# Full attention of a two-layer block: scores in five single PSUM banks, projection units in a bank of their own, head norms of four units at once

**Profiler page.** One profiled execution on the slowest core, in us unless ns is written; L12 is line 12 of the kernel. 1 busy time (PEld: TensorE's weight loads), 2 busy tenths in 40 slices (PEclk: granted clock), 3 DMA queues, 4 the chain that ended last, 5 costly groups with the idle time before them and its releaser, 6 DMA issues.

```text
span 1735.7 us, 19362 instructions; the slowest of 8 cores (1713.3 to 1735.7 us)
## 1 busy us (share of the span) xinstructions
PE 1273.7 (73%) x6537; PEld 539.0 (31%) x6648; DVE 1167.8 (67%) x1892; ACT 1111.2 (64%) x1214; POOL 177.5 (10%) x267
## 2 busy tenths in 40 slices
PE   0047868776777775459999888687888888876884
PEld 0012223222222331224334555465333333312231
DVE  8899979999999899466877121375444443427775
ACT  1278459998998989353442222453777777787881
POOL 2000012111111000002310000132100000000000
PEclk9998989999999896789999888756999999989997
DMA  8265355545665673494544788432111111131233
GB/s 191 73 156 105 61 94 122 143 114 127 138 170 124 137 186 98 132 250 120 108 70 140 194 236 225 114 53 54 38 21 26 20 24 25 25 73 55 97 116 109
DMA packets 156875, 189.38 MB, mean 109 GB/s; under 512 B 113338, under 2 KB 114202, under 8 KB 152522
## 3 DMA queue, kind: packets, MB, share of 16 engines
q1 hardware_dynamic: 138202, 115.06, 24.3%
q0 software_dynamic: 18576, 73.07, 20.3%
HBM read 158.10 MB, written 51.05 MB: 121 GB/s over the span
## 4 chain that ended last, share of the span: by engine, by line
PE 33%; DVE 31%; ACT 16%; issue 9%; DMA 8%; SPq 1%; POOLq 0%; DVEq 0%; ACTq 0%; POOL 0%; another core or an unknown queue 0%
PE PS L1738 6%; PE PS L2186 6%; PE PS L2223 4%; PE PS L2206 4%; DMA g<-xs 3%; DVE cs L1288 3%; DVE vt L1261 3%; ACT pt L2309 2%; PE PS L1541 2%; DMA rnx<-rnd 2%; ACT wgu L2309 2%; DVE ang L1249 2%; DVE vt L1269 2%; DVE cs L1291 2%; DVE qa L462 2%
## 5 line engine op out<-in xcount | busy, mean ns | idle before, releaser
L2309 ACT ACTIVATE wgu<-PS,negb 128x1024 bf16<-128x1024 f32 (+2 forms) x128 | 122.4, 986 | 36.1 <-PE PS L2206 35.9
L1156 ACT ACTIVATE trig<-ang 128x2048 bf16<-128x2048 int16 x64 | 122.0, 1906 | 29.4 <-DVE ang L1249 27.7
L2309 ACT ACTIVATE pt<-PS,negb 128x1024 bf16<-128x1024 f32 (+2 forms) x128 | 121.3, 978 | 30.2 <-PE PS L2206 29.9
L981 PE MATMUL PS<-xn_fm,wz 128*128 128x512 bf16 x503 | 120.2, 392 | 18.2 <-POOLq L134 8.6
L2186 PE MATMUL PS<-RQ,wgu 128*128 128x512 bf16 x500 | 127.5, 398 | 7.9 <-DMA RQ<-wgu 7.2
L1169 ACT ACTIVATE sq<-cs 128x2052 bf16<-128x2052 bf16 x64 | 121.8, 1903 | 5.0 <-DVE cs L1295 5.0
L1056 PE MATMUL PS<-sq,heads 128*32 128x256 bf16 x512 | 44.6, 302 | 104.5 <-ACT sq L1169 104.1
L1738 PE MATMUL PS<-xn_fm,wgu 128*128 128x512 bf16 x504 | 117.7, 385 | 0.6 <-issue 0.2
L2206 PE MATMUL PS<-RK,RV 64*128 64x512 bf16 (+3 forms) x640 | 88.9, 354 | 37.1 <-ACT pt L2309 15.0
L994 PE MATMUL PS<-zr,wz 128*128 128x512 bf16 x252 | 96.8, 535 | 5.9 <-ACT zr L1121 5.5
L683 PE MATMUL PS<-wqT,xq_t 128*128 128x512 bf16 x250 | 70.4, 428 | 33.9 <-DMA xq_t<-xq_st 33.3
(11 more groups left out here) (321 smaller groups left out, 2835.2 us busy)
## 6 DMA issues: line engine op xcount, KB each, us to landing
wz<-l_wz POOLq DMA_DIRECT2D x32, 384.0 KB, 6.7
wgu<-l_we POOLq DMA_DIRECT2D x12, 1024.0 KB, 11.3
we_bf<-wgu SPq DMA_DIRECT2D x12, 1024.0 KB, 9.0
xt<-x SPq DMA_DIRECT2D x8, 1024.0 KB, 6.5
wgu<-l_wproj POOLq DMA_DIRECT2D x32, 256.0 KB
RQ<-x SPq DMA_DIRECT2D x16, 512.0 KB, 4.0
out<-RQ SPq DMA_DIRECT2D x16, 512.0 KB, 2.9
xs<-c_zero SPq DMA_DIRECT2D x15, 512.0 KB, 8.4
```

What stands on the lines that cost most here:

```text
L981: mm = te.matmul(P[:, s * 512:(s + 1) * 512], wz[n % 3][:, dc * 128:(dc + 1) * 128], xn_fm[:, dc * T + h * W + s * 512:dc * T + h * W + s ...
L1156: sc.activation(K.trig[k][:], part, AF.Sin, bias=0.0, scale=TWO_PI / TURN)._wait_ge(S.ang_v, s + 1).then_inc(S.trig)
L2309: sc.activation(K.pt[n % NPT][:, 0:width], PS[:, o:o + width], AF.Exp, bias=K.negb2[:, 2 * p + r:2 * p + r + 1], scale=0.125)._wait_ge(S.s ...
```

**Timings so far.**

| | before |
|---|---|
| median of 3 runs | 1738.99 us (1731.76 to 1803.33) |
| profiled execution | 1737.3 us, span 1735.7 us on the slowest core |
| spans of the 8 cores | 1713.3 to 1735.7 us |
| mean granted TensorE clock | 0.895 to 0.902 of full |
| TensorE matmul busy | 1273.7 us (73%) |
| VectorE busy | 1167.8 us (67%) |
| ScalarE busy | 1111.2 us (64%) |

**Task.**

```python
qa = (A_hidden @ Wqa.T + bqa).reshape(b, s, NH, HD).transpose(0, 2, 1, 3)
ka = (A_hidden @ Wka.T + bka).reshape(b, s, NH, HD).transpose(0, 2, 1, 3)
g = jnp.einsum('bhqd,bhkd->bhqk', qa, ka) * SCALE
g = jnp.where(causal[None, None], g, -jnp.inf)
pg = jax.nn.softmax(g, axis=-1)
out = jnp.einsum('bhqk,bhkd->bhqd', pg, A)
out = out.transpose(0, 2, 1, 3).reshape(b, s, H)
return out @ Wd.T + bd
...
x = x + s * g
```

**Modification.** Scores go round five single banks: a head's two score blocks take two banks in turn (the last, narrow diagonal pair of a block takes one), and each block of columns waits only for the earlier user of its own bank. Where the two banks of a head aren't neighbours in order (the fifth and then the first), its exp is done in two activations. Units, norm sums and dense halves of the 160 steps use the sixth bank, one after the other. The squares of four units are kept, and their norms are summed after every fourth unit by four matmuls of 32 output columns each, side by side in the array, with one reduce for the four. Ahead of the steps and behind them everything goes round all six banks.

```diff
-    K.hb = K.sbuf("hb", (128, 128), BF16)
-    K.half2 = K.sbuf("half2", (128, 2), F32)
+    K.hb = K.sbuf("hb", (128, 32), BF16)
+    K.half2 = K.sbuf("half2", (32, 2), F32)
...
-    ve.memset(K.half2[:], 0.0).then_inc(*c.next())
+    ve.memset(K.half2[:, 0:1], 0.0)
+    ve.memset(K.half2[:, 1:2], 1.0 / 31.0).then_inc(*c.next())
     ve.wait_ge(*c.last())
-    for r in TWO:
-        ve.memset(K.half2[r * 64:r * 64 + 64, r:r + 1], 1.0)
-        i = ve.memset(K.hb[r * 64:r * 64 + 64, r * 64:r * 64 + 64], 1.0)
-    i.then_inc(S.l1init)
+    ve.memset(K.half2[0:1, 0:1], 1.0)
+    ve.memset(K.half2[0:1, 1:2], 0.0)
+    ve.memset(K.hb[0:64, 0:1], 1.0)
+    ve.memset(K.hb[64:128, 1:32], 1.0).then_inc(S.l1init)
...
-NB = 3
...
-    K.sq2 = [K.sbuf(f"sq2{i}", (128, 512), BF16) for i in TWO]
+    K.sq4 = [K.sbuf(f"sq4{i}", (128, 512), BF16)[:] for i in TWO]
+    K.sq4 += [K.g0[:, 15 * D + i * 512:15 * D + (i + 1) * 512] for i in TWO]
     K.onesf = K.RV[:, 16384:16640].bitcast(F32)
-    K.nmx = K.sbuf("nmx", (128, 16), F32)
+    K.nmx = K.sbuf("nmx", (128, 4), F32)
+    K.gm = K.sbuf("gm", (32, 8), F32)
...
+NSB = 5
+SIDE = 5
+
+
 def full_plan():
 
 
-    ring = [("u", u) for u in range(10)] + [("b", 0)]
+    order = [("u", u) for u in range(10)]
+    order[5:5] = [("n", 1)]
+    order[10:10] = [("n", 2)]
+    order.append(("b", 0))
     dense, done = [], []
+    start = len(order)
     for s, (p, b, k2) in enumerate(STEPS):
         u = unit_of(s)
-        if u is not None and u <= 64:
-            ring.append(("u", u))
+        if u is not None and u < 64:
+            order.append(("u", u))
+        if u is not None and u % 4 == 0:
+            order.append(("n", u // 4))
         if s in HALVES:
-            ring.append(("d", len(dense)))
+            order.append(("d", len(dense)))
             dense.append(HALVES[s])
-        ring += [("s", 2 * s), ("s", 2 * s + 1)]
+        order += [("s", 2 * s), ("s", 2 * s + 1)]
         if u is not None and u % 8 == 1 and u > 9:
-            ring.append(("b", u // 8 - 1))
+            order.append(("b", u // 8 - 1))
         if k2 == 2 * b + 1:
             done.append((b, p))
+    end = len(order)
     for i in range(8):
         for s in TWO:
             if (i, s) not in dense:
-                ring.append(("d", len(dense)))
+                order.append(("d", len(dense)))
                 dense.append((i, s))
-    return ring, dense, done
-
-
-def blocks_of(b, k2):
-
-
-    blocks, o = [], 0
-    for kt in (2 * k2, 2 * k2 + 1):
+    banks, was, last, at = {}, {}, {}, 0
+    for i, (kind, n) in enumerate(order):
+        if i < start or i >= end:
+            own = [(i if i < start else i - end + SIDE) % 6]
+        elif kind in "ud":
+            own = [SIDE]
+        else:
+            two = kind == "s" and STEPS[n // 2][2] != 2 * STEPS[n // 2][1] + 1
+            own = [(at + k) % NSB for k in range(1 + two)]
+            at += 1 + two
+        banks[kind, n] = own
+        was[kind, n] = [last.get(k) for k in own]
+        for k in own:
+            last[k] = (kind, n)
+    return banks, was, dense, done
+
+
+def blocks_of(s, own):
+
+
+    p, b, k2 = STEPS[s]
+    blocks = []
+    for k, kt in enumerate((2 * k2, 2 * k2 + 1)):
         off = max(0, kt - 4 * b) * 128
-        w = 512 - off
-        if o // 512 != (o + w - 1) // 512:
-            o = 512
-        blocks.append((kt, off, w, o))
-        o += w
-    return blocks, o
+        if len(own) == 1:
+            a, o = own[0] * 512 + 256 * k, 256 * k
+        else:
+            a, o = own[k] * 512, 512 * k
+        blocks.append((kt, off, 512 - off, a, o))
+    return blocks
...
-    for i in (14, 15):
-        fetch_results(gp, K, i)
+    fetch_results(gp, K, 14)
     gp.wait_ge(S.un, 64)
     gp.dma_start(out=K.wdT, in_=K.H["l1_wdT"][:, :]).then_inc(S.d_wdT, 16)
     gp.dma_start(out=K.bd, in_=K.H["l1_bd"][:, :]).then_inc(S.d_wdT, 16)
+    gp.wait_ge(S.nm, 16)
+    fetch_results(gp, K, 15)
...
-    ring, dense_order, done = full_plan()
-    at = {key: i for i, key in enumerate(ring)}
-
-    freed = {"u": lambda u: (S.red, u) if u else (S.ev, 1), "b": lambda p: (S.nb2, p + 1),
+    banks, was, dense_order, done = full_plan()
+
+    freed = {"u": lambda u: (S.ev, u + 1), "n": lambda k: (S.red, k), "b": lambda p: (S.nb2, p + 1),
              "s": lambda n: (S.ex, n + 1), "d": lambda j: (S.dmul, j + 1)}
 
-    def bank(kind, n):
-        i = at[kind, n]
-        if i >= NB:
-            was, k = ring[i - NB]
-            te.wait_ge(*freed[was](k))
-        return (i % NB) * 1024
+    def bank(kind, n, k=0):
+        if was[kind, n][k]:
+            kind0, n0 = was[kind, n][k]
+            te.wait_ge(*freed[kind0](n0))
+        return banks[kind, n][k] * 512
 
     def unit(u):
         n = 16 + u // 4
-        o = bank("u", u)
         if u < 64:
+            o = bank("u", u)
             for dc in range(8):
                 mm = te.matmul(PS[:, o:o + 512], K.wp[n % 2][:, dc * 128:(dc + 1) * 128],
                                RQ[:, dc * T + (u % 4) * 512:dc * T + (u % 4 + 1) * 512],
@@ -2189,26 +2216,33 @@
                 if u % 4 == 0 and dc == 0:
                     mm._wait_ge(S.d_wp[n % 2], 16 * (n // 2 + 1))
             mm.then_inc(S.un)
-        if u > 0:
-            te.matmul(PS[:, o + 512:o + 1024], K.hb[:], K.sq2[(u - 1) % 2][:], start=True,
-                      stop=True)._wait_ge(S.s2, u).then_inc(S.nm)
+        if u > 0 and u % 4 == 0:
+            o = bank("n", u // 4)
+            for g in range(4):
+                mm = te.matmul(PS[32 * g:32 * g + 32, o:o + 512], K.hb[:], K.sq4[g],
+                               start=True, stop=True, tile_position=(0, 32 * g))
+                if g == 0:
+                    mm._wait_ge(S.s2, u)
+            mm.then_inc(S.nm)
...
-        te.matmul(PS[:, o:o + 2], K.onesf, K.nbt[:, 6:8], start=True, stop=True)._wait_ge(S.nb, p + 1).then_inc(S.nb_t)
+        te.matmul(PS[:, o:o + 2], K.onesf[0:32, :], K.nbt[0:32, 6:8], start=True, stop=True)._wait_ge(S.nb, p + 1).then_inc(S.nb_t)
 
     def scores(s):
         p, b, k2 = STEPS[s]
-        base = [bank("s", 2 * s), bank("s", 2 * s + 1)]
-        for last, (kt, off, w, o) in enumerate(blocks_of(b, k2)[0]):
+        for k in TWO:
             for r in TWO:
-                a = base[r] + o
+                own = banks["s", 2 * s + r]
+                if k < len(own):
+                    bank("s", 2 * s + r, k)
+                kt, off, w, a, _ = blocks_of(s, own)[k]
                 mm = te.matmul(PS[:, a:a + w],
                                KA[64 * r:64 * r + 64, p * T + kt * 128:p * T + (kt + 1) * 128],
                                QA[64 * r:64 * r + 64,
                                   p * T + b * 512 + off:p * T + b * 512 + off + w],
                                start=True, stop=True, tile_position=(64 * r, 0))
-                if last:
+                if k == 1:
...
-        if 2 <= u < 10:
-            sc.wait_ge(S.nm, u - 1)
-        sc.activation(K.sq2[u % 2][:], dst, AF.Square, bias=0.0, scale=1.0)._wait_ge(S.ev, u + 1).then_inc(S.s2)
+        if 4 <= u < 10:
+            sc.wait_ge(S.nm, u // 4)
+        sc.activation(K.sq4[u % 4], dst, AF.Square, bias=0.0, scale=1.0)._wait_ge(S.ev, u + 1).then_inc(S.s2)
...
         for r in TWO:
             n = 2 * s + r
-            o = (at["s", n] % NB) * 1024
+            own = banks["s", n]
+            parts = [(a, o, w) for _, _, w, a, o in blocks_of(s, own)]
+            if len(own) == 1 or own[0] < own[1]:
+                parts = [(parts[0][0], 0, parts[1][1] + parts[1][2])]
             if n >= NPT:
                 sc.wait_ge(S.pv, n - NPT + 1)
             if r == 0 and k2 == 0:
                 sc.wait_ge(S.nb2, p + 1)
-            sc.activation(K.pt[n % NPT][:, 0:width], PS[:, o:o + width], AF.Exp,
-                          bias=K.negb2[:, 2 * p + r:2 * p + r + 1], scale=0.125)._wait_ge(S.sc, n + 1).then_inc(S.ex)
+            for k, (a, o, w) in enumerate(parts):
+                i = sc.activation(K.pt[n % NPT][:, o:o + w], PS[:, a:a + w], AF.Exp,
+                                  bias=K.negb2[:, 2 * p + r:2 * p + r + 1], scale=0.125)
+                if k == 0:
+                    i._wait_ge(S.sc, n + 1)
+            i.then_inc(S.ex)
...
     def bank(kind, n):
-        return (at[kind, n] % NB) * 1024
+        return banks[kind, n][0] * 512
 
     def unit(u):
-        o = bank("u", u)
         n = 16 + u // 4
         if u < 64:
+            o = bank("u", u)
             ve.tensor_scalar(out=unit_place(K, u), in0=PS[:, o:o + 512],
                              scalar1=K.bproj[:, wp_chunk(n):wp_chunk(n) + 1], scalar2=None,
                              op0=ALU.add)._wait_ge(S.un, u + 1).then_inc(S.ev)
-        if u > 0:
-            k = ((u - 1) // 8 % 2) * 8 + (u - 1) % 8
-            ve.tensor_reduce(nmx[:, k:k + 1], PS[:, o + 512:o + 1024], AX.X,
-                             ALU.max)._wait_ge(S.nm, u).then_inc(S.red)
```

(49 more changed lines are left out.)

**Forecast.** It took TensorE and ScalarE to be late in turns in this stage; -12 + 3 + 12 + 11 + 6 - 6 was called some 12 us slower, rounded to 10: 1749 us, 8 times in 10 between 1718 and 1776.

**After the run.** Run time went up by 1.2%.

| | before | after |
|---|---|---|
| median | 1741.59 us (4 runs) | 1758.91 us (4 runs, 1757.47 to 1759.43) |
| ratio to before | | 1.0117, 95% interval 1.0071 to 1.0163 |
| profiled execution's span, slowest core | 1735.7 us | 1757.9 us |
| granted TensorE clock, mean of each core | 0.895 to 0.902 | 0.874 to 0.885 |

What follows compares the result with a forecast made beforehand.

Steps and rivals of the forecast that it cites:

- two ill-matched engines take turns in this stage: Changed stage: ScalarE idles for scores in steps with a unit (25.5 + 23.4 us), TensorE waits for exps in steps without.
- The fall of the ring to five banks and the weighing queued behind the last block: Last score block waits for previous step's second-head exp, weighing starts 0.5 us later; about 45 steps, half felt, 11 us.
- The wait for a unit's eviction ahead of its norm sums: Every fourth unit, TensorE waits about 0.9 us for eviction of the bank just filled; 13 steps, 12 us added.
- The norm matmuls saved: On TensorE, each unit's norm matmul goes, perhaps 0.25 us; 12 us saved for 50 units, groups of four give back 3.
- The split exps: On ScalarE, about 50 exps split at a fixed 0.26 us each; 13 us, of which half shows.
- The 6 us expected back in the last 48 steps: Last 48 steps: dense halves no longer push scores round the ring, narrow diagonals take one bank; 6 us may come back.
- The strongest way to the other side: Units in their own bank let scores run ahead; half of ScalarE's 49 us waits goes, 24 us less, 1715 us.

**Why the prediction was right or wrong.**

The main cause of the measured outcome: score blocks got five PSUM banks where the three slots before had six, and units moved to the sixth. A step has four score blocks of a bank each. With six banks in turn, the last of them, in a step without a unit, reuses a bank of the step before's first head; with five it reuses one of the second head, and waits for an exp that ends about 1 us later. The weighing is queued on TensorE behind that block, so it waits too (in one step of the traces it starts 0.79 us after the start of the second head's exp before the change, and 1.56 us after it), the next unit starts later, and ScalarE then runs out of scores. That wait alone, put into the kernel before, cost 22 us (ratio 1.0128); the whole change cost 20 us (1.0117); and giving the scores back a ring of six banks, with the single banks and the grouped norms kept and the units in the same ring, took 36 us off (0.9908).

The prediction said 1749 us, within 2% and rather slower, in a range of 1718 to 1776. The measured 1758.91 us is in the range, and the direction, slower, was right. Its terms, one by one:

- It said that two ill-matched engines take turns in this stage, ScalarE idle ahead of steps with a unit and TensorE in plain ones. The traces agree, and this fits with a delay of TensorE in a plain step being felt: ScalarE's waits for scores on the slowest core grew from 81.2 to 98.6 us.
- The fall of the ring to five banks and the weighing queued behind the last block: the mechanism was right, the size was not. The prediction gave it 11 us, taking 45 steps of 0.5 us and half of it felt. The wait alone, put into the kernel before, measured 22 us. The waiting steps are more (53 plain ones, 103 in all), the weighing starts 0.77 us later in the step above and not 0.5, and a block that waits alone also loses its twin: a lone one takes 0.37 to 0.39 us by its record, while two blocks of different heads run side by side in TensorE. How much each part gives was only bounded: in the kernel after, issuing the block behind the first weighing in the plain steps that wait took 13.5 us off. The page "TensorE: Matmul & The Clock Gate" of the Trainium skill, in the part on packing small matmuls (The mechanism), states that matmuls on different row groups of the array overlap; the trace before agrees, with four such blocks in 0.61 us.
- The wait for a unit's eviction ahead of its norm sums, 12 us: this step was wrong. The prediction, and the description of the change ahead of it, had the norm sums in the units' bank. The plan gives the sixth bank only to units and dense halves; the norm sums take a bank of the scores' ring. The trace after shows them starting as the unit ends, 0.11 us ahead of the start of its eviction, and so in all groups of the steps that have a unit's matmuls:

```profile
1299.15 1.89 PE L2213 MATMUL PS<-RQ,wgu 128*128 128x512 bf16 x8
1300.97 0.39 PE L2222 MATMUL PS<-sq,hb 128*32 128x512 bf16 x2
1300.98 0.39 PE L2222 MATMUL PS<-g,hb 128*32 128x512 bf16 x2
1301.08 0.75 DVE L2406 TENSOR_SCALAR RV<-PS,bproj 128x512 bf16<-128x512 f32 x1 [5.31 <-PE PS L2213]
```

- The norm matmuls saved, 12 us less 3 for the groups of four: too much. With the grouping alone, on the ring of before, the kernel took 5.5 us less (0.9968) and not 9. The four matmuls of 32 columns do run side by side (all start within 10 ns and take 0.39 us each, above).
- The split exps, 13 us on ScalarE of which half shows: right in size, by luck. Split alone, with all else as before, they cost 5.7 us (1.0033, interval 0.7 to 11 us), though there were 40 and not 50, and each costs ScalarE 0.16 us and not 0.26: two of 512 columns take 1.26 to 1.27 us together, one of 1024 takes 1.11. The prediction's 0.26 is right for the records one by one (0.68 us for 512 columns), but one exp starts some 0.1 us before the one ahead of it ends. That makes 6.4 us of work, of which by the middle value nearly all was felt and not half.
- The 6 us expected back in the last 48 steps: wrong. From the last unit to the last weighing the stage took 187.8 us instead of 180.3, as half of the two-bank steps there have the late last block too, and with that wait alone added to the kernel before it took 187.0.

The prediction's sum, as written, adds up to 14, was called 12 and rounded to 10. Its 12 us for the eviction weren't there, and that made up for more than half of what the ring, the norms and the last steps were given too little (11, 3.5 and 6 us): that the total came this near to the measured 20 is in part luck. The parts measured alone do add up: -5.5 for the norms, +22 for the late block, +5.7 for the splits, 22 us against the measured 20, each of them known to about 5 us. Nothing that exceeds this uncertainty is left for the units' bank of their own. The strongest way to the other side, that units in their own bank let scores run ahead, was wrong for five banks: ScalarE's waits grew.

**What to carry to other kernels.**

Count buffers against the order of issue: for each user of a ring, ask which earlier result it waits for and what is queued behind it on the same in-order engine. Splitting a ring into a smaller one and a private buffer can shift that wait by one user in every round, and here that one user was worth 22 us, more than the 5.5 that the grouped norms saved. Where such a wait can't be avoided, put work that is ready ahead of the waiting instruction (13.5 us here), but only where it would wait: doing the same where a block was ready beside its twin made those steps longer.

**What the runs showed of the hardware that wasn't expected.**

When the kernel after issued the last score block of every step between the two heads' weighings, the steps with a unit became 0.2 to 0.6 us longer (3.71 to 3.91 and 3.33 to 3.94 us), and TensorE's busy time on score matmuls between 1240 and 1500 us rose from 60.70 us for 314 of them to 77.37 for 320. In these steps the block had been ready and had run beside its twin, on different rows of the array; moved, it ran alone. That the lost pairing is the reason fits this but was not shown: the second head's scores also came later.

The granted clock of after (0.874 to 0.885) was lower than before (0.895 to 0.902), but it didn't decide these times. The kernel before with the late block alone had 0.893 to 0.899 and was as slow as after; the kernel with everything on a ring of six banks had 0.882 to 0.900 and was the fastest of all. After itself took 1757.5 us in a run with a mean of 0.885 and 1759.4 with 0.879. And the kernel before had a mean of 0.894 on one chip and 0.883 on another, and took 1734 and 1737 us there. By that last pair the difference of 0.018 between before and after would be worth some 4 us (an estimate), so the clock can account for a few of the 20 us and not for most of them.
